# Batch 7's projection moved forward in the head of a sandwich-block kernel, with spare products and an earlier third stack

## The diff under test

In the head, the projection of batch 7 to q and k moves from behind max score 8 to behind max score 1, and its projection to v behind max score 2 (the loop runs two heads ahead of its max scores). VectorE's `rest_of(7)` moves from after max 9 to after max 3, and its middle part is now cast by ScalarE. From h = 5 to h = 15 of the head, 11 times, TensorE makes one more float32 product of 128x128 by 128 columns, into a bank whose contents are overwritten later (`keep_busy`). On SyncE, the parts of batch 2 are sent before the first shift rows, stack 2 is read right after these and then the parts of batch 3 are sent, still in the head; the parts of batches 4 to 7 are sent in step 0, behind its first shift rows.

```diff
@@ SyncE
                     stack_most(1)
                     stack_rest(1)
+                    send_parts(2)
                     shift_rows(0, 0)
-                    for b in range(2, NB - 1):
-                        send_parts(b)
+                    stack_most(2)
+                    stack_rest(2)
+                    send_parts(3)
                     return
                 if e:
                     shift_rows(n, 1)
                 if n == 0:
-                    send_parts(NB - 1)
-                if n + 2 < NB:
+                    for b in range(4, NB):
+                        send_parts(b)
+                if 0 < n < NB - 2:
                     stack_most(n + 2)
                     stack_rest(n + 2)
                 if m:
@@ TensorE
+            def keep_busy():
+
+                nc.tensor.matmul(ps_exp[0][:, 0:P], wv_sb[:, :], wqk_sb[:, 0, :], start=True, stop=True)
...
-                    if n < 0 and h == 10:
+                    if n < 0 and h == 3:
                         project_qk(NB - 1)
+                    if n < 0 and h == 4:
                         project_v(NB - 1)
+                    if n < 0 and h > 4:
+                        keep_busy()
@@ ScalarE
+            def last_middle_part():
+                act.wait_ge(s_rest, NB)
+                nc.scalar.copy(parts[:, NB - 1, :, 1, :], rest1[:, (NB - 1) % 2]).then_inc(s_mid, 1)
...
-                    if n < 0 and h == 10:
+                    if n < 0 and h == 3:
                         v_out(NB - 2)
                         high_part(NB - 1)
                         v_out(NB - 1)
+                        last_middle_part()
@@ VectorE
-                    if n < 0 and h == 11:
+                    if n < 0 and h == 5:
                         rest_of(NB - 1)
-                        middle_part(NB - 1)
```

## The program it belongs to

```python
def attn(hidden_state, w_q, w_k, w_v, w_o):
    q = _split_heads(hidden_state @ w_q.T)      # 16 heads of 8
    k = _split_heads(hidden_state @ w_k.T)
    v = _split_heads(hidden_state @ w_v.T)
    qk = jnp.einsum('bhqd,bhkd->bhqk', q, k) / DENOM
    attn = jax.nn.softmax(qk, axis=-1)
    ctx = jnp.einsum('bhqk,bhkd->bhqd', attn, v)
    ctx = ctx.transpose(0, 2, 1, 3).reshape(hidden_state.shape[0], hidden_state.shape[1], D)
    return ctx @ w_o.T

x = x + _layernorm(attn(_layernorm(x, axis=-1), ...), axis=-1)
x = x + _layernorm(ffn(_layernorm(x, axis=-1), ...), axis=-1)   # ffn: norms, a dense layer, 8 experts, top 2
```

## The kernel as it stood

| | before |
|---|---|
| time, median of 3 runs (lowest, highest) | 338.63 us (334.68, 344.89) |
| time of the profiled execution | 334.09 us |
| its span | 332.2 us |
| granted TensorE clock, mean | 0.938 of full speed |
| TensorE matmul busy | 286.1 us (86%) |
| VectorE busy | 228.9 us (69%) |
| ScalarE busy | 168.9 us (51%) |
| GpSimd busy | 174.8 us (53%) |
| chain that ended last, by engine | PE 58%, DVE 23%, DMA 4%, POOL 4%, issue 4%, ACT 3% |

### Its profile

The page is one execution under the profiler, slowest core; times in us unless marked ns, Lnnn a source line. Parts: engine busy times, 40 slices in busy tenths (PEclk is TensorE's granted clock), DMA queues, the critical chain, the costliest instruction groups (busy, mean ns, idle before and its releaser), DMA issues.

```text
span 332.2 us, 7621 instructions
## 1 busy us (share of the span) xinstructions
PE 286.1 (86%) x2384; PEld 214.3 (64%) x2384; DVE 228.9 (69%) x666; ACT 168.9 (51%) x368; POOL 174.8 (53%) x310
## 2 busy tenths in 40 slices
PE   0787699999999999999988799999999999998640
PEld 0573354546565656565534689989899999995320
DVE  6678585779797979798864468867865555552170
ACT  2553256777877777777876443343332333330060
POOL 4376130032567677676777766756732444443072
PEclk9978658999999999999995999999999999998985
DMA  7144655352535353530342211112223111000712
GB/s 208 44 123 156 206 150 152 97 158 92 153 97 162 108 163 100 160 114 27 98 129 60 57 31 44 44 43 71 91 74 76 45 42 42 16 18 8 241 43 95
DMA packets 24565, 31.88 MB, mean 96 GB/s; under 512 B 3727, under 2 KB 19218, under 8 KB 23520
## 3 DMA queue, kind: packets, MB, share of 16 engines
q1 hardware_dynamic: 22192, 27.08, 27.7%
q0 software_dynamic: 2336, 4.34, 4.0%
HBM read 22.21 MB, written 9.52 MB: 95 GB/s over the span
## 4 chain that ended last, share of the span: by engine, by line
PE 58%; DVE 23%; DMA 4%; POOL 4%; issue 4%; ACT 3%; SPq 0%; POOLq 0%; ACTq 0%; DVEq 0%
PE ps L651 20%; DVE neg_max L1044 12%; PE ps L665 11%; PE ps L507 7%; PE ps L480 5%; PE ps L493 3%; PE ps L464 3%; PE ps L529 2%; DMA stacks<-shiftT 2%; DMA stacks<-routed_results 2%; POOL routed_rows L1521 1%; PE ps L642 1%; ACT probs L837 1%; DVE ctx_sb L1058 1%; DVE h_sb L1066 1%
## 5 line engine op out<-in xcount | busy, mean ns | idle before, releaser
L1044 DVE TENSOR_REDUCE neg_max<-ps 128x2 f32<-128x512 f32 x128 | 84.6, 685 | 19.4 <-PE ps L480 18.0
L837 ACT ACTIVATE probs<-ps 128x512 f32<-128x512 f32 x128 | 73.9, 596 | 30.9 <-PE ps L493 29.8
L651 PE MATMUL ps<-rT,w_now 128*128 128x128 f32 x624 | 79.3, 276 | 0.6 <-issue 0.6
L651 PEld LDWEIGHTS ps<-rT,w_now 128*128 128x128 f32 x624 | 74.8, 192 | 1.0 <-issue 0.8
L1586 POOL DMA_INDIRECT routed_results<-early,rows_in x39 | 45.6, 1170 | 48.8 <-DVE early L1199 43.5
L480 PE MATMUL ps<-stacks 72*128 72x256 bf16 x256 | 52.6, 290 | 6.3 <-DVE neg_max L1044 5.6
L493 PE MATMUL ps<-stacks 74*128 74x256 bf16 x256 | 51.2, 284 | 3.7 <-ACT probs L837 2.8
L929 ACT ACTIVATE silu<-ps 128x512 f32<-128x512 f32 x39 | 23.3, 597 | 59.0 <-PE ps L651 57.6
L665 PE MATMUL ps<-down_sb,hidT 128*128 x312 | 42.4, 279 | 3.5 <-ACT rT L923 1.5
L665 PEld LDWEIGHTS ps<-down_sb,hidT 128*128 128x128 f32 x312 | 37.9, 192 | 5.1 <-issue 4.8
L480 PEld LDWEIGHTS ps<-stacks 72*128 72x128 bf16 x256 | 19.5, 102 | 33.3 <-DVE neg_max L1044 22.6
(11 more groups left out here) (157 smaller groups left out, 383.1 us busy)
## 6 DMA issues: line engine op xcount, KB each, us to landing
stacks<-qk_parts SPq DMA_DIRECT2D x42, 192.0 KB
gate_up_sb<-gate_up_dram SPq DMA_DIRECT2D x8, 512.0 KB
qk_parts<-gate_up_sb SPq DMA_DIRECT2D x16, 192.0 KB, 2.2
rows_in<-routed_rows SPq DMA_DIRECT2D x39, 66.0 KB, 1.9
down_sb<-down_dram SPq DMA_DIRECT2D x8, 256.0 KB
stacks<-routed_results SPq DMA_DIRECT2D x6, 256.0 KB, 5.2
stacks<-qk_parts SPq DMA_DIRECT2D x12, 96.0 KB
out_dram<-stacks SPq DMA_DIRECT2D x8, 128.0 KB, 1.8
```

The source lines that it names most:

```text
L651: last = nc.tensor.matmul(bank_[p][:, k * P:k * P + P], w_now[:, p, half * INTER + k * P:half * INTER + k * P + P], rT[:, p, :], start=Tru ...
L837: nc.scalar.activation(probs[:, h % 8, :, :].rearrange("p t s -> p (t s)"), ps_exp[h % 2][:, :], ACT.Exp, scale=SCALE).then_inc(s_exp, 1)
L1044: nc.vector.tensor_reduce(neg_max[:, b % 2, :, h:h + 1], ps_max[h % 2][:, :].rearrange("p (t k) -> p t k", t=QT), AX.X, ALU.max, negate=Tr ...
```

## Measured

Slower: a run takes 1.8% more time than it did.

| | before | after |
|---|---|---|
| time, median of 20 runs (lowest, highest) | 338.61 us (332.35, 349.37) | 340.61 us (337.86, 349.22) |
| ratio to before, 95% interval | | 1.0175 (1.0152 to 1.0197) |
| time of the profiled execution | 334.09 us | 339.05 us |
| its span | 332.2 us | 337.2 us |
| mean granted clock | 0.938 | 0.943 |

The kernel became slower, by about 1.75%.

What follows compares the result with a forecast made beforehand. The prediction took VectorE's row of maxima to bound the head, broken by TensorE with batch 7's projection; 2.4 + 2.8 - 1.5 + 0.8 = 4.5 us off 338.6 us gives 334 us, between 328 and 340.

Steps and rivals of the forecast that it cites:

- The head: Head: batch 7's projection nearly free on TensorE and the cast on ScalarE; up to 3.3 us, less about 0.9, saves 2.4 us.
- Full clock in step 0: Step 0: if spare products keep the clock high, TensorE's time per head falls and first values' products halve; about 2.8 us.
- slow case: Clock falls anyway, spare products cost about 0.5 us each for 11 heads, shift rows await whole stack: 342 us; chance 0.07.
- The second shift rows behind stack 2: Batch 0, step 0: stack 2 goes out ahead of these rows, delaying head 8's exponentials; charged 1.5 us.
- The next shift rows: The shift rows after batch 0's second ones, free of the stack, give back about 0.8 us.

## Looking back

### Why the prediction was wrong

The forecast was 334 us, 4.5 us faster; measured is a median of 340.61 us against 338.61 us and a ratio of 1.0175, slower. The forecast had four terms.

**The head, 2.4 us: right in kind, too small.** Moving batch 7's projection out of the maxima's way was to save 2.4 us. The first exponentials start at 37.86 us instead of 42.58 us, 4.7 us sooner: the projection ran at full clock (1.03 us instead of 2.00 us) and TensorE's clock stayed full from 28 us through the maxima. At head 7 of batch 0 the lead was 6.7 us. Of either figure, 1.2 us was luck as far as the forecast goes: the kernel before had been at half clock from 17.8 to 21.2 us and reached its first maxima at 29.20 us instead of 28.03 us, ahead of anything that the change touches.

**Full clock in step 0, 2.8 us: this is the step that failed.** The forecast let the spare products in the head keep the clock high through the following step. With them it was full through the head and until TensorE ran out of work at 44 us. Then TensorE idled for 5.99 us, the clock fell to half at 46.2 us and stayed there until 66.7 us, while the kernel before, in its two traces, was back at full clock at 52.0 and 51.7 us. The forecast counted the clock as a gain of the spare products and did not ask what the wait it had itself foreseen would do to it. Its own slow case, 342 us at a chance of 0.07, is the nearest to what came: the clock fell and the shift rows waited for the whole stack. The price that it gave the spare products of the head was not paid, as the clock fell only behind them.

**The second shift rows behind stack 2, charged at 1.5 us: a wait came, but of 5.99 us.** These are the rows that head 8's exponentials need. The delay of 3.46 us that the forecast used was read from a case where stack 2 had been issued some time before. Two things were missing. Batch 2's parts, issued behind stack 1, needed 7.12 us to land, and stack 2 must wait for them; so SyncE was busy issuing it when the shift rows were ready at 40.82 us, and they left 3.07 us late. Then they landed 6.05 us after issue. The Trainium skill, DMA: Bandwidth & Descriptors, section "Queues, rings and completion order", says that a transfer's semaphore is raised only after every earlier write of the same DMA engine, which is in line with 8 KB of shift rows landing 6.05 us after issue when stack 2 stood before them.

**The next shift rows, 0.8 us back: lost.** Free of the stack, batch 1's first shift rows were to land sooner. They were no longer on the chain of waits, as TensorE at half clock came to them late: that point came 2.3 us later than before (batch 1's first exponentials at 61.72 instead of 59.45 us).

The main cause of the measured outcome is the new order on SyncE's queue. It brought the second shift rows of batch 0, ready at 40.82 us, to TensorE only at 49.94 us, and the 5.99 us wait was followed by 20 us of half clock. Four measurements bear on it. The new order alone, put into the kernel before, costs a ratio of 1.0187 (1.0106 to 1.0268), as much as the whole change; the change with the old order is at 1.0047 (0.9936 to 1.0157). With 20 useless products in the wait, and the shift rows just as late, the clock stayed full, batch 2's second shift rows were issued at 77.54 us instead of the change's 83.64 us, and the median fell from 340.61 to 335.41 us. With the old order and still more spare products, neither the 6 us wait nor, up to that mark, the half clock was left: 73.61 us there and a ratio of 0.9776 (0.9671 to 0.9881).

Read as a sum of single traces against the kernel before's 79.68 us: with both troubles gone the change is 6.1 us ahead (73.61); the late transfers take 3.9 us (77.54); the half clock takes 6.1 us (83.64); that is 4.0 us behind, of the 5.0 us by which the profiled executions differ. The first step of this sum holds the spare products of step 0 and the 1.2 us of luck as well. By the ratios 1.0175, 1.0020 and 0.9776 the half clock took 1.6% and the late transfers 2.4%, the other way round, with intervals of about 1% on either side of the last two; so which of the two is the larger is not settled.

One link is weaker than the rest. In the trace with the new order alone TensorE waited only 0.47 us for those shift rows, and its clock had fallen at 29.3 us, before the first moved transfer was issued at 31.06 us. That kernel took 339.25 to 342.92 us in four executions, and 8 of the 20 executions of the kernel before are above 339 us too. So what the order costs by itself, without the earlier projection, and by what path, is less sure than what it costs inside the change.

The Trainium skill, TensorE: Matmul & The Clock Gate, section "What's actually happening", puts it thus: "the default state is throttled, and activity releases the throttle." The traces agree in one direction: the clock fell 2.2 us into the idle wait, and it stayed up when 4.63 us of the wait were filled with products that nobody reads. In the other direction they differ, and the measurement decides: with TensorE busy for 8.00 of 8.00 us, twice in a row from 50 us on, the granted clock stayed at 0.50, and it came back only at 66.7 us.

What stays open: why the clock did not return before 64 to 67 us in the traces of the change, of the new order alone and of the old order with the spare products, though TensorE's records show it busy nearly all the time from 50, 42 and 35 us on; and why it fell at 33.9 us with the old order and the spare products, and not in the change, with the same work on TensorE up to there. The length of a gap does not tell: the clock outlived waits of 0.62 and 1.61 us in the kernel with the filled wait and fell 0.8 us behind one of 0.91 us in another. Moving only stack 2 behind the shift rows did not help (1.0161, 1.0083 to 1.0239): it may be that batch 2's parts ahead of the first shift rows do harm too, or that this kernel lost its clock for a reason of its own; the two were not told apart.

### What to carry to other kernels

Before a large transfer is moved ahead of a small one on the same queue, ask three times: when its own input lands, how long its issue blocks the queue, and how far behind it the small one will land; a lead won upstream (6.7 us here) makes the small transfer needed sooner and the wait longer. A wait on TensorE is to be priced with the half clock behind it: here 6 us of waiting was followed by 20 us of half clock, which cost another 6.1 us in the traces compared. Spare products paid where they filled most of a long wait or stood in every head of a stretch: 20 of them in the wait took 5.2 us off the change's median, and 30 over the head and the next step, with the early projection and the queue order untouched, made the kernel 2.2% faster than before. The 11 in the head alone did not: with the old order the ratio was 1.0047, and in the one trace of it the clock fell among them. And before a lead is credited to an edit, compare the two traces ahead of the first thing that it touches; here they were already 1.2 us apart.

### What the hardware showed that was not expected

Useless work made the kernel faster: 20 more float32 products in a wait that stayed as long took the ratio from 1.0175 to 1.0020. Half clock, once there, was hard to leave in a stretch of short products, bfloat16 scores and float32 products with the values: with TensorE busy for 8.00 of 8.00 us by its records, twice in a row, it stayed at 0.50. And the second of the two 192 KB transfers of batch 2's parts took 7.12 us to land, issued behind a stack's 1.15 MB (six transfers of 192 KB), against a median of 2.2 us for such a transfer in the kernel before.
